# First attention of an eight-stage kernel: the chunk that holds the token's own offset does three offsets instead of four, with constant activations made once

## The diff under test

The chunk that holds offset 63 (q = 3, k = 3, c = 3: one in 16, two in a batch) does its subtractions and activations for three offsets. Its fourth set of matmuls reads two tiles, `own_bond` and `own_dmg`, which ScalarE makes once at the start of the stage as Gelu of the bias alone. TensorE waits for both before the first chunk. The number of matmuls and their shapes stay.

```diff
+    OWN_CHUNK = 15
...
+        own_bond = s.sb(f"{tag}_own_bond", [P, T])
+        own_dmg = s.sb(f"{tag}_own_dmg", [P, T])
...
+        own_ready = s.sem(f"{tag}_own_ready")
...
+        def offsets(n):
+
+            return 3 if n % 16 == OWN_CHUNK else 4
...
-                later = bass.AP(tensor=row.tensor, offset=row.offset + 16 * q + k + t0, ap=[part, [4, 4], [1, T - t0]])
-                own = bass.AP(tensor=row.tensor, offset=row.offset + W1 + t0, ap=[part, [0, 4], [1, T - t0]])
-                return pool.tensor_tensor(dmg[:, n % RING, :, t0:], later, own, ALU.subtract)
+                later = bass.AP(tensor=row.tensor, offset=row.offset + 16 * q + k + t0, ap=[part, [4, offsets(n)], [1, T - t0]])
+                own = bass.AP(tensor=row.tensor, offset=row.offset + W1 + t0, ap=[part, [0, offsets(n)], [1, T - t0]])
+                return pool.tensor_tensor(dmg[:, n % RING, 0:offsets(n), t0:], later, own, ALU.subtract)
...
-            def logits(b, n, bank, data, wname):
+            def logits(b, n, bank, data, own, wname):
...
-                                   data[:, n % RING, c, t0:], start=(k == 0), stop=(k == 3))
+                                   data[:, n % RING, c, t0:] if c < offsets(n) else own[:, t0:],
+                                   start=(k == 0), stop=(k == 3))
...
+            pe.wait_ge(own_ready, 2)
             batches(pe, body, tail)
...
             act.wait_ge(pos_kept, 2)
+            act.wait_ge(set_up, 6)
+            nought = a_pad[:, 0, 0:1].to_broadcast([P, T])
+            act.activation(own_bond[:, :], nought, GATE, bias=pos[:, 63:64]).then_inc(own_ready, 1)
+            act.activation(own_dmg[:, :], nought, GATE, bias=W["b_dmg"]).then_inc(own_ready, 1)
...
-                    act.activation(bond[:, n % RING, :, t0:], bond[:, n % RING, :, t0:], GATE)\
+                    act.activation(bond[:, n % RING, 0:offsets(n), t0:], bond[:, n % RING, 0:offsets(n), t0:], GATE)\
...
-                    act.activation(dmg[:, n % RING, :, t0:], dmg[:, n % RING, :, t0:], GATE, bias=W["b_dmg"])\
+                    act.activation(dmg[:, n % RING, 0:offsets(n), t0:], dmg[:, n % RING, 0:offsets(n), t0:], GATE,
+                                   bias=W["b_dmg"])\
...
-                    for c in range(4):
+                    for c in range(offsets(n)):
                         d = 16 * q + 4 * c + k
```

More of the change, by code:

```diff
@@ L1892, in body @@
                     pe.wait_ge(bond_gelu.sem, bond_gelu.at(b, n + 1))
-                    logits(b, n, gq % 2, bond, "w_bond").then_inc(bond_used.sem, 1)
+                    logits(b, n, gq % 2, bond, own_bond, "w_bond").then_inc(bond_used.sem, 1)
                     if k == 0 and (gq >= 1 or before is not None):
@@ L1896, in body @@
                     pe.wait_ge(dmg_gelu.sem, dmg_gelu.at(b, n + 1))
-                    logits(b, n, DMG, dmg, "w_dmg_out").then_inc(dmg_used.sem, 1)
+                    logits(b, n, DMG, dmg, own_dmg, "w_dmg_out").then_inc(dmg_used.sem, 1)
                     if n % 16 in PREP:
```

## The program it belongs to

```python
disp = (x @ W_disp).reshape(B, T, 16, 16).transpose(0, 2, 1, 3)
disp_win = _windows(disp, 64)                    # the 64 tokens up to and with the own one
strain = disp_win - disp[:, :, :, None, :]
bond_act = gelu(strain @ W_strain + rel_emb @ W_pos, approximate=False)
bond_logits = (bond_act @ W_bond)[..., 0]
damage_act = gelu(strain @ W_dmg + b_dmg, approximate=False)
damage = sigmoid((damage_act @ W_dmg_out)[..., 0] + b_dmg_out[0])
logits = where(cmask, bond_logits - 10.0 * damage, -inf)
weights = softmax(logits, axis=-1)
out = einsum('bntd,bntde->bnte', weights, val_win)
return out.transpose(0, 2, 1, 3).reshape(B, T, C) @ W_cproj
```

## Where the time went without the edit

| | before |
|---|---|
| median of 3 runs | 4424.21 us (4422.41 to 4425.1) |
| profiled execution, its own time | 4420.82 us |
| its span | 4418.9 us |
| mean granted TensorE clock, share of full | 0.956 |
| busy in the span: PE, DVE, ACT, POOL | 87%, 70%, 62%, 36% |
| first attention, GpSimd's subtractions | first starts at 26.3 us, last at 1045.7 us |
| in 560 to 690 us: PE, DVE, ACT, POOL busy | 101.01, 119.12, 125.37, 125.78 of 130 us |

### Its profile

The page is one execution under the profiler, slowest core; times in us unless marked ns, Lnnn a source line. Parts: engine busy times, 40 slices in busy tenths (PEclk is TensorE's granted clock), DMA queues, the critical chain, the costliest instruction groups (busy, mean ns, idle before and its releaser), DMA issues. The chain is left out here.

```text
span 4418.9 us, 70062 instructions
## 1 busy us (share of the span) xinstructions
PE 3828.6 (87%) x24474; PEld 1532.1 (35%) x24474; DVE 3100.5 (70%) x4838; ACT 2747.3 (62%) x4407; POOL 1609.4 (36%) x1140
## 2 busy tenths in 40 slices
PE   5677777776999999997999988888888789999987
PEld 0122222223434444443444432222222244444443
DVE  5899999996566664554555558888889366666664
ACT  7999999996335554225322236777778566666664
POOL 7999999995222220000200001122210143333331
PEclk9999999998899999999999998999999799999999
DMA  1222333334132313331333221111110232222221
GB/s 69 39 35 49 61 60 61 58 41 80 59 81 45 54 27 91 99 99 45 125 102 104 98 73 25 25 25 26 36 33 5 66 78 70 69 70 70 71 69 39
DMA packets 225119, 268.86 MB, mean 61 GB/s; under 512 B 94952, under 2 KB 134248, under 8 KB 223984
## 3 DMA queue, kind: packets, MB, share of 16 engines
q1 hardware_dynamic: 224752, 264.11, 24.8%
HBM read 164.63 MB, written 36.45 MB: 46 GB/s over the span
## 5 line engine op out<-in xcount | busy, mean ns | idle before, releaser
L1776 POOL TENSOR_TENSOR a_dmg<-a_d_pad 128x1856 f32<-128x1856 f32 (+3 forms) x256 | 1002.5, 3972 | 36.3 <-PE PS L1883 21.1
L1456 ACT ACTIVATE a_probs<-PS 128x512 f32<-128x512 f32 x1024 | 539.7, 604 | 225.0 <-PE PS L1294 223.8
L2085 DVE SCALAR_TENSOR_TENSOR a_bond<-a_a_pad,a_pos,PS 128x512 f32<-128x512 f32 (+3 forms) x1024 | 665.2, 714 | 0.3 <-PE PS L1883 0.3
L1505 DVE TENSOR_REDUCE a_mx<-PS 128x2 f32<-128x1024 f32 x512 | 601.7, 1218 | 54.3 <-PE PS L1281 44.7
L592 ACT ACTIVATE m_silu<-PS 128x512 f32<-128x512 f32 x344 | 205.4, 597 | 625.9 <-PE PS L521 624.7
L1965 ACT ACTIVATE a_dmg<-a_dmg,w_a 128x1856 f32<-128x1856 f32 (+3 forms) x256 | 489.7, 1913 | 4.0 <-POOL a_dmg L1776 4.0
L1957 ACT ACTIVATE a_bond<-a_bond 128x1856 f32<-128x1856 f32 (+3 forms) x256 | 466.8, 1823 | 25.9 <-DVE a_bond L2085 24.8
L686 DVE TENSOR_TENSOR m_prod<-m_silu,PS 128x512 f32<-128x512 f32 x344 | 236.3, 687 | 298.4 <-PE PS L525 289.4
L1883 PE MATMUL PS<-a_dmg,w_a 128*32 128x480 f32 (+3 forms) x2048 | 279.9, 620 | 132.6 <-ACT a_dmg L1965 131.8
L1883 PE MATMUL PS<-a_bond,w_a 128*32 128x480 f32 (+3 forms) x2048 | 284.9, 630 | 122.1 <-ACT a_bond L1957 109.3
L521 PE MATMUL PS<-X,w_m 128*128 128x512 f32 x688 | 358.3, 603 | 0.0
(11 more groups left out here) (310 smaller groups left out, 6305.4 us busy)
## 6 DMA issues: line engine op xcount, KB each, us to landing
f_swap<-f_crossed SPq DMA_DIRECT2D x512, 64.0 KB, 2.0
m_spread<-scratch SPq DMA_DIRECT2D x152, 192.0 KB, 2.8
m_spread<-scratch SPq DMA_DIRECT2D x208, 128.0 KB, 2.9
scratch<-a_probs SPq DMA_DIRECT2D x64, 256.0 KB, 10.8
f_v_even<-f_v SPq DMA_DIRECT2D x128, 128.0 KB, 2.3
strip_scratch<-a_parts SPq DMA_DIRECT2D x96, 128.0 KB, 2.3
m_spread<-scratch SPq DMA_DIRECT2D x48, 256.0 KB, 3.8
m_spread<-scratch SPq DMA_DIRECT2D x144, 64.0 KB, 2.7
```

The source lines that it names most:

```text
L1456: act.activation(probs[:, step % RING, j, :], PS[:, 4 + v % 3, :], ACT.Exp)\
L1505: dve.tensor_reduce(mx[:, g % 2, tt, 2 * pr:2 * pr + 2], PS[:, bank:bank + 2, :], AX, ALU.max, negate=True).then_inc(maxed.sem, 1)
L1776: return pool.tensor_tensor(dmg[:, n % RING, :, t0:], later, own, ALU.subtract)
L2085: m = dve.scalar_tensor_tensor(bond[:, n % RING, c, t0:], a_pad[:, g, d + t0:d + T], pos[:, d:d + 1], PS[:, OWN + g, t0:], ALU.add, ALU.su ...
```

## Measured

About level: a run takes 0.37% less time than it did.

The kernel after took 4402.79 us, the median of 5 runs (4400.35 to 4412.5), and the kernel before 4423.82 us beside it (5 runs, 4420.38 to 4425.1). The ratio on record is 0.9963, with a 95% interval of 0.995 to 0.9976: faster, by 0.24 to 0.5%. It is not the quotient of the two medians, which is 0.9952; it stands for 16.4 us, the interval for 10.6 to 22.1 us. The median lies 4.2 us under the low end of the range that was given. The forecast of 4411.8 us is a ratio of 0.9973 to 4423.82 us, which is inside the interval.

A forecast was written before the change was run, and what follows sets the result against it. ScalarE was taken to pace the first attention, for short stretches VectorE; between 11.8 and 13.6 us plus up to 1.3 us at the start, some lost, was taken as 12.4 us: 4411.8 us, range 4407 to 4418.

The forecast's parts named there:

- ScalarE's term: First attention, 16 chunks: two activations each 512 columns shorter, 0.42 us apiece, worth 13.6 us where ScalarE is full.
- VectorE's term: First attention, 16 chunks: one 737 ns subtraction fewer in each, 11.8 us, gained where ScalarE waits for VectorE.
- GpSimd's term: First attention, 16 chunks: a quarter of 3988 ns saved in each, 16 us, most only lengthening GpSimd's waits.
- The 1.3 us at the start: Stage start: ScalarE's table load moves ahead of its wait, so up to 1.3 us more may be gained.
- The other side: Shifted order adds one 3.3 us VectorE wait for TensorE per batch, 26.4 us, giving 4438.2 us; slower 0.02.

The follow-up runs named there:

- ScalarE's part alone: Kernel after, but VectorE and GpSimd make all four offsets in every chunk, only ScalarE's activations (with their constants) shortened: 4408.74 us, ratio 0.9975 to before.
- the constants alone: Kernel after with every chunk whole on all engines, leaving only the two unread constant activations at the start, table load ahead: 4422.56 us, ratio 1.0003 to before.

## Looking back

### Why the prediction was right, and where its terms were off

**The main cause.** The kernel is faster because ScalarE's activations are shorter in the 16 chunks (steps of four offsets) that hold a token's own offset, and ScalarE sets the pace of the first attention through all but its first batch and a quarter. With ScalarE's two activations made whole again and everything else left short, the kernel took 4419.36 us against 4420.39 before (ratio 0.9996, 0.9986 to 1.0005): no gain left. With ScalarE's part alone it took 4408.74 us against 4420.93 (0.9975, 0.9966 to 0.9985), where the full change gave 4402.81 us (0.9966) on the same chip. So without ScalarE's part nothing is gained, and alone it brings 12.2 of 18.1 us.

**ScalarE's term, right.** The forecast was 0.42 us for each of 32 activations, 13.6 us. They went from 1991 to 1562 ns and from 1902 to 1470 ns, 0.43 us each, 13.8 us. The last Gelu of the stage ended 14.0 us earlier, but not by this term alone: GpSimd's shorter subtraction gave 1.4 us in the first batch and a quarter, in ScalarE's place, and one batch without a fall of TensorE's clock gave 1.3 us. Behind that a batch gained 1.4 to 1.9 us where the clock did the same in both traces, for two chunks of 0.86 us. The slope is (1991 - 1562) / 512 = 0.84 ns a column. The Trainium skill, page "ScalarE: Activation LUTs", section "What ACT_TABLE_LOAD costs", gives 280 ns and 0.833 ns a column for an activation with a bias from memory; that makes an estimate of 1986 and 1560 ns, and the trace agrees.

**VectorE's term, wrong.** The gain was put between VectorE's 11.8 us and ScalarE's 13.6 us, since ScalarE waits 18.4 us in 600 us for VectorE's subtractions. That wait is real, but VectorE's own saving is worth nothing: with all its subtractions back the chunks ended no later (last Gelu at 1039.72 us), ScalarE's wait stayed at 18.0 us, and VectorE waited 5.9 us less for TensorE. VectorE waits for TensorE, which waits for ScalarE, so a chunk in which VectorE is shorter only makes it wait longer. The short waits of ScalarE come at other chunks (ahead of the shortened Gelu of the bond input its idle time is 0.0), where VectorE carries copies and softmax steps between its subtractions.

**GpSimd's term, wrong in the first batch and a quarter.** It was called slack. That holds behind them, where ScalarE does not wait for it in any trace. In them ScalarE does wait for it, in the trace of before nine times and 4.0 us in all, the last time before 182.28 us, and there GpSimd paces: the first pass of exponentials, which ScalarE makes a quarter into the second batch, started at 184.06 us after, at 185.53 us with GpSimd's subtractions made whole again, and at 185.49 us before. The second pass came 2.8 us earlier than before, 1.4 us by GpSimd ahead of the first pass and 1.4 us by ScalarE behind it. The averages over 300 to 900 us could not show this, as the waits lie ahead of them. In time GpSimd's part may be worth more: with it made whole again the kernel took 4414.51 us, a ratio of 0.9979 (0.9969 to 0.999) against 0.9963. The last Gelu came 4.4 us later than after, of which 3.2 us stand in batches in which TensorE's clock fell once more or for longer. Whether the longer subtractions bring those falls is not shown.

**The 1.3 us at the start, wrong.** The table load did leave the path (first Gelu at 31.86 and not 32.99 us), but with the constants alone in place the first pass of exponentials started at 185.54 us as before and the ratio was 1.0003. The start was taken up in the first batch and a quarter, where ScalarE waits for GpSimd.

**The other side.** The strongest way to a slower kernel was one more wait of VectorE for TensorE in each batch, of 3.3 us. It did not come: VectorE's wait at the values was 16.3 us in 600 us before and after, and its two other waits for TensorE fell from 16.0 to 13.9 and from 5.1 to 4.0 us.

**What was luck.** The 12.4 us of the forecast were put together from ScalarE's term, VectorE's smaller one as the lower bound, and a share of the 1.3 us at the start. The last two brought nothing, and 1.4 us of GpSimd's and 1.3 us of the clock came in unforeseen. That these nearly cancel is luck; only the size of ScalarE's term was foreseen for the right reason.

**Why the median fell further than 12.4 us.** The median fell 21 us in the first comparison and 18 us in the second; the chunks of the stage account for 14.0 us, which lies inside the 95% interval of the first fall, 10.6 to 22.1 us (from the ratios 0.9976 and 0.995). Two things are seen in the traces that are not the change's. One batch of the after trace, without the fall of TensorE's clock that its counterpart had, is 1.3 of the 14.0 us. And the tail, where TensorE waits for the band to come back from DRAM, took 18.7 us at its longest in the one trace of before; the traces of the kernel after and of the constants alone have this:

```profile
PE PS L1860 <- DMA a_band<-scratch: 18.3, 3, 15.1
```

```profile
PE PS L1860 <- DMA a_band<-scratch: 17.5, 2, 15.4
```

The constants alone are no faster than before, so a shorter wait there is not what the change brings; the long one belongs to that single trace. What is left of the gap is open, and it may be noise: the single runs of before reached from 4413.48 to 4434.3 us, and in the eight traces the part of the program behind the first attention, the same code in all, took from 3271 to 3283 us (span less the start of ScalarE's first exponentials of the next stage).

### What to carry to other kernels

When several engines are 95% busy, keeping the saving of each one alone, or giving each one back, tells which saving counts: here VectorE's was worth nothing, ScalarE's alone two thirds of the gain, and without ScalarE's nothing was left. A wait of engine A for engine B does not make B the limit where B itself waits, through a third engine, for A. Nor is an engine the limit because it never waits: GpSimd ran 297 us without a wait, and paced for only the first part of them. Ask for each stretch of a stage who waits for whom; at the start of a pipeline it can be another pair than in its middle.

### What the runs showed of the hardware

**One fall of TensorE's clock is there in some batches and not in others, and it costs 1.3 us.** From the second batch on the clock falls to half in each batch behind an idle time of 6 us, at the same place. The fall that differs comes at the head of a batch, where TensorE is idle for nearly 3 us. Windows of the kernel after at two such places, then of ScalarE's part alone (busy us and count of PE, PEld, DVE, ACT, POOL; granted clock; DMA share; GB/s):

```profile
409.00:415.00 6.00, 4.11 (x18) 0.91 (x18) 2.20 (x4) 6.00 (x5) 6.00 (x3) 0.72 0.01 3
...
792.00:798.00 6.00, 3.64 (x28) 0.90 (x28) 3.77 (x7) 6.00 (x6) 6.00 (x3) 1.00 0.01 3
```

```profile
409.00:415.00 6.00, 3.10 (x26) 0.73 (x18) 4.41 (x8) 6.00 (x5) 6.00 (x3) 1.00 0.02 5
...
794.00:800.00 6.00, 5.74 (x22) 1.32 (x26) 1.64 (x4) 6.00 (x5) 6.00 (x3) 0.52 0.01 3
```

The marks (starts of ScalarE's passes of exponentials) that follow come 127.96 us (clock 0.72) and 126.68 us (1.00) behind the ones before them in the kernel after, and 126.77 us (1.00) and 129.32 us (0.52) with ScalarE's part alone; in that last batch the clock fell at other places too. TensorE's timeline of the kernel after shows what led up to both:

```profile
410.89 1.78 PE L1894 MATMUL PS<-a_bond,w_a 128*32 128x464 f32 x8 [2.94 <-issue]
...
794.36 0.99 PE L1894 MATMUL PS<-a_bond,w_a 128*32 128x464 f32 x8 [2.63 <-issue]
```

An idle time of 2.94 us was followed by eight matmuls at the 1.2 GHz level (1.78 us, granted clock 0.50), one of 2.63 us by the same eight at 2.4 GHz (0.99 us, 1.00). It is not the length that decides, as these two lines show, of the kernel before and of ScalarE's part alone:

```profile
803.80 1.78 PE L1883 MATMUL PS<-a_bond,w_a 128*32 128x464 f32 x8 [2.58 <-issue]
```

```profile
412.39 0.99 PE L1894 MATMUL PS<-a_bond,w_a 128*32 128x464 f32 x8 [2.90 <-issue]
```

Behind 2.58 us the clock was low, and behind 2.90 us it was full and stayed so over the window of 409 to 415 us. The Trainium skill, page "TensorE: Matmul & The Clock Gate", section "What's actually happening", tells of two levels that follow how busy the engine has lately been, and of a phase that does not start with the kernel; by that rule gaps of like length may be followed by either level, and the traces agree. The fall reaches the stage's time: VectorE copies the next projection only when TensorE has made it, and waited 3.92 us for it behind the fall at 410.89 us and 2.23 us at 794 us, where there was none; ScalarE's waits for VectorE were 1.2 us in 395 to 425 us and 0.4 us in 779 to 809 us.

**GpSimd's time does not go by columns.** In the kernel after, four offsets of 512 columns took 3949 ns and three took 3256 ns, 82% for 75% of the work; four of 496 took 4105 ns, longer than four of 512.
